# Quantile aggregation on a graph: the last group turned class by class, the second one-hots at layer 12, degrees coded between exchanges, the first list reordered

**Profile.** One profiled execution on the slowest core, in us unless ns is written; L12 is line 12 of the kernel. 1 busy time (PEld: TensorE's weight loads), 2 busy tenths in 40 slices (PEclk: granted clock), 3 DMA queues, 4 the chain that ended last, 5 costly groups with the idle time before them and its releaser, 6 DMA issues.

```text
span 567.8 us, 10104 instructions
## 1 busy us (share of the span) xinstructions
PE 386.8 (68%) x3141; PEld 252.7 (45%) x3141; DVE 451.9 (80%) x1817; ACT 258.2 (45%) x765; POOL 381.8 (67%) x389
## 2 busy tenths in 40 slices
PE   3586878684045667857993768666983789825986
PEld 1263646453043445443553436353562445622533
DVE  3589989999999498997999588978899939995302
ACT  4556455545045734643364844301363823626151
POOL 5004777787777777877777777778777778777100
PEclk9997677868556779597995689596985689776998
DMA  7975785678211385655125373211136311231002
GB/s 258 265 290 167 170 205 180 195 187 187 51 25 22 27 165 177 212 165 109 22 45 42 24 172 65 62 24 24 24 40 83 22 25 25 42 78 26 7 0 41
DMA packets 56993, 56.14 MB, mean 99 GB/s; under 512 B 41320, under 2 KB 43240, under 8 KB 56936
## 3 DMA queue, kind: packets, MB, share of 16 engines
q1 hardware_dynamic: 29288, 39.96, 22.0%
q0 software_dynamic: 11008, 11.29, 17.6%
q10 hardware_dynamic: 16640, 4.20, 3.3%
HBM read 49.13 MB, written 6.29 MB: 98 GB/s over the span
## 4 chain that ended last, share of the span: by engine, by line
DVE 50%; PE 34%; issue 5%; ACT 5%; DMA 3%; SPq 2%; DVEq 0%; ACTq 0%
DVE arena L828 14%; DVE arena L837 11%; PE ps L1299 8%; DVE onehot L643 6%; PE ps L1239 6%; PE ps L1314 4%; PE ps L1277 3%; PE ps L1321 3%; DMA adj_ring<-in_adj 3%; PE ps L1318 2%; ACT parts L1131 2%; PE ps L1264 2%; DVE top_hot L701 2%; ACT arena L1113 1%; PE ps L1306 1%
## 5 line engine op out<-in xcount | busy, mean ns | idle before, releaser
L589 POOL DMA_INDIRECT arena<-table,nidx x344 | 374.0, 1087 | 145.1 <-issue 104.5
L1299 PE MATMUL ps<-arena,ident 128*128 128x128 f32 (+1 forms) x280 | 79.6, 463 | 79.8 <-ACT arena L1113 79.8
L828 DVE TENSOR_TENSOR arena<-arena 128x128 f32<-128x128 f32 (+1 forms) x416 | 110.3, 310 | 13.8 <-DMA arena<-table,nidx 8.3
L1113 ACT ACTIVATE arena<-arena,wgt 128x64 f32<-128x64 f32 x352 | 85.8, 337 | 61.0 <-DVE arena L837 61.0
L837 DVE TENSOR_TENSOR arena<-arena 128x128 f32<-128x128 f32 (+1 forms) x392 | 103.3, 305 | 1.2
L1299 PEld LDWEIGHTS ps<-arena,ident 128*128 128x128 f32 x280 | 60.8, 286 | 97.6 <-ACT arena L1113 88.3
L1040 ACT ACTIVATE signs<-adj_ring,below 128x1024 f16<-128x1024 f32 x64 | 73.1, 1149 | 12.6 <-DMA adj_ring<-in_adj 12.4
L1227 PE MATMUL ps<-signs,eyes 128*128 128x256 f16 x256 | 50.9, 336 | 0.0
L1239 PE MATMUL ps<-signs,top_hot 128*128 128x256 f16 x256 | 46.8, 368 | 0.0
L1314 PE MATMUL ps<-onehot,parts 128*128 128x512 f16 x112 | 32.9, 440 | 14.7 <-issue 9.2
L1239 PEld LDWEIGHTS ps<-signs,top_hot 128*128 128x128 f16 x256 | 32.9, 131 | 13.5 <-issue 1.8
(11 more groups left out here) (164 smaller groups left out, 530.4 us busy)
## 6 DMA issues: line engine op xcount, KB each, us to landing
adj_ring<-in_adj SPq DMA_DIRECT2D x64, 512.0 KB, 5.0
arena<-table,nidx POOLq DMA_INDIRECT x344, 2.6
table<-xh ACTq DMA_DIRECT2D x8, 256.0 KB, 2.8
h_rows<-xh ACTq DMA_DIRECT2D x8, 256.0 KB, 3.6
xr<-in_x SPq DMA_DIRECT2D x8, 256.0 KB, 6.1
out<-yb SPq DMA_DIRECT2D x6, 256.0 KB, 2.7
out<-yb SPq DMA_DIRECT2D x4, 128.0 KB, 2.1
xh<-in_x SPq DMA_DIRECT2D x1, 256.0 KB, 3.0
```

The costliest lines, as they stand in the source:

```text
L589: pool.indirect_dma_start(out=wires(g, k)[:, s, r * len(GROUPS[g]) + i, :], out_offset=None, in_=tables[b][:, :], in_offset=bass.IndirectO ...
L828: mins.append(note(nc.vector.tensor_tensor(G[:, mn, :, :], G[:, sa, :, :], G[:, sb_, :, :], ALU.min)))
L1113: last = act.activation(col, col, ACT.Copy, scale=wgt[:, b % NB, r0 + t, r:r + 1])
L1299: last = nc.tensor.matmul(bank[:, fill:fill + n, :], ident[:, :], G[:, where[r], :, :], start=first and r == 0, stop=False, skip_group_che ...
```

**Starting point.**

| | before |
|---|---|
| time, median of 3 runs | 570.58 us (567.85 to 571.2) |
| the profiled execution | 569.54 us, span 567.8 us |
| granted TensorE clock, mean | 0.789 of full |
| GpSimd busy | 381.8 us (67%), 344 gathers 374.0 us |
| VectorE busy | 451.9 us (80%) |
| TensorE busy | 386.8 us (68%) |
| ScalarE busy | 258.2 us (45%) |

**Reference program.**

```python
def _weighted_nanquantile_agg(x, valid):
    vals = jnp.where(valid[..., None], x[:, None, :, :], big)
    sv = jnp.sort(vals, axis=2)
    ...
    for tau, wt in zip(TAUS, QWEIGHTS):          # 0.25, 0.5, 0.75
        pos = jnp.clip(tau * (mf - 1.0), 0.0)
        ...
        q = gather(lo) * (1.0 - frac) + gather(hi) * frac
        agg = agg + wt * q
    ...

    ...
    adj_d = _dilate_adj(adj, mask)
    agg = _weighted_nanquantile_agg(x, adj_d > 0)
    out = (1.0 + EPS_GIN) * x + agg
    h = jax.nn.relu(jnp.einsum('bnc,ch->bnh', out, W1) + b1)
    y = jnp.einsum('bnh,ho->bno', h, W2) + b2
    return y * mask[..., None].astype(dtp)
h = jnp.maximum(_layernorm(x, axis=-1), 0.0)
x = x + _L0_gnn_ref(h, adj, nodemask, ...)
```

**Patch.** Five things. The last group's classes 1, 2, 3, 4 and 5 each end a chunk (before, 2, 3 and 5). The second finished batch's one-hots are made behind layer 12 of class 0's network instead of layer 6. Where a list follows a sort, its degrees are coded, counted and its last pairs folded at class 3 of that sort. In the list, the top one-hots come before the residual and before the last pairs' maxima; for batch 0 three of four pairs are folded and read before the degrees, the ring's four slots are loaded at once, the bulk of x is loaded four tiles later, the standard deviation is taken halfway through the signs, and batch 1's statistics stand behind list 0. A pair of tiles is folded with one matmul per quarter, 512 columns wide, instead of two.

```diff
@@ -82,6 +82,7 @@
     HT = T // 2
     PAIRS = T // 2
     UNITS = PAIRS + 2
+    EARLY = PAIRS - 1
     DEG = 18
     TOPS = 16
     RANKS = 12
@@ -130,7 +131,7 @@
 
 
     CUTS = {g: (2, 5) for g in range(len(GROUPS))}
-    CUTS[len(GROUPS) - 1] = (2, 3, 5)
+    CUTS[len(GROUPS) - 1] = (1, 2, 3, 4, 5)
     chunks, columns = {}, {}
     n_chunk = 0
     for g in range(len(GROUPS)):
@@ -146,6 +147,8 @@
         assert fill == 0
     chunks_through = {g: max(chunks[g, k][0] for k in range(NK)) + 1 for g in range(len(GROUPS))}
     LATE = len(GROUPS) - 1
+
+    CODED = 3
     GC = T * max(len(bs) for bs in GROUPS)
 
 
...
@@ -455,8 +458,8 @@
                 sp.dma_start(adj_ring[:, c % NRING, :, :],
                              adj_t[:, c * CH:(c + 1) * CH, :]).then_inc(adj_in[c % NRING], 16)
 
-            load_adj(0)
-            load_adj(1)
+            for c in range(NRING):
+                load_adj(c)
             sp.dma_start(mask8[:, :], nodemask.rearrange("b (t p) -> (b t) p", p=P)).then_inc(small_in, 16)
             sp.dma_start(w1s[0:C, :], W1).then_inc(small_in, 16)
             sp.dma_start(w1s[C:2 * C, :], W1).then_inc(small_in, 16)
@@ -484,8 +487,8 @@
                 sp.dma_start(out_t[:, b * T + half * HT:b * T + (half + 1) * HT, :],
                              yb[:, n % NY, cut, :]).then_inc(out_done[n % NY], 16)
 
-            for c in range(2, NT // CH):
-                if c == T // CH:
+            for c in range(NRING, NT // CH):
+                if c == T // CH + NRING:
                     sp.wait_ge(x_in, 16)
                     sp.dma_start(xh[:, T:NT, :], x_t[:, T:NT, :]).then_inc(x_in, 16)
                 if c == (NT - T // 2) // CH:
...
...
@@ -655,9 +658,19 @@
                                                                ALU.add, ALU.mult))
                 dve.wait_ge(*last)
 
-            def list_rows(b):
+            def top_entries(b, i):
+                u = unit_no(b, i)
+                dve.wait_ge(folded, u + 1)
+                note(nc.vector.max(ent[:, 2 * i, :], fold_ps[:, u % 2, 0, :]))
+                return note(nc.vector.max(ent[:, 2 * i + 1, :], fold_ps[:, u % 2, 1, :]), fold_free)
+
+            def code_degrees(b):
+
                 s = b % 2
                 cut = slice(b * T, (b + 1) * T)
+                if b == 0:
+                    for i in range(EARLY):
+                        top_entries(b, i)
                 dve.wait_ge(signed, (b + 1) * T)
                 step(nc.vector.tensor_scalar(accc[:, :], acc[:, cut], float(2 * (DEG - 1) - N), None, ALU.min))
                 shape = [P, T, DEG]
@@ -673,14 +686,14 @@
                 note(nc.vector.tensor_copy(recm[:, s, :, R_DEG], accc[:, :]), rec_ready)
                 note(nc.vector.tensor_copy(recm[:, s, :, R_MASK], mask[:, cut]), rec_ready)
 
-                def top_entries(i):
-                    u = unit_no(b, i)
-                    dve.wait_ge(folded, u + 1)
-                    note(nc.vector.max(ent[:, 2 * i, :], fold_ps[:, u % 2, 0, :]))
-                    return note(nc.vector.max(ent[:, 2 * i + 1, :], fold_ps[:, u % 2, 1, :]), fold_free)
-
-                for i in range(PAIRS // 2):
-                    top_entries(i)
+                if b >= 1:
+                    for i in range(PAIRS // 2):
+                        top_entries(b, i)
+                return hot_made
+
+            def list_rows(b, hot_made):
+                s = b % 2
+                cut = slice(b * T, (b + 1) * T)
                 dve.wait_ge(*hot_made)
                 dve.wait_ge(counted, b + 1)
                 step(nc.vector.tensor_tensor(ptmp[:, :, :], dcol[:, :, :], pos_ps, ALU.mult))
@@ -689,17 +702,17 @@
                 hot_user_done(dve, use)
                 for t in range(T):
                     hot = make_hot(use, t, posd[:, t:t + 1])
+                dve.wait_ge(*hot)
+                for q in range(FOLD):
+                    note(nc.vector.tensor_scalar(top_hot[:, q, :, :], onehot[:, :, 0:P], float(512 << q), None,
+                                                 ALU.mult), top_hot_ready)
+                for i in range(EARLY if b == 0 else PAIRS // 2, PAIRS):
+                    last_ent = top_entries(b, i)
                 dve.wait_ge(high_ready, b + 1)
                 if b >= 1:
                     dve.wait_ge(mid_ready, b)
                 note(nc.vector.scalar_tensor_tensor(res[:, :, :], xh[:, cut, :], UP, recm[:, s, :, R_H:RW],
                                                     ALU.mult, ALU.subtract), res_ready)
-                for i in range(PAIRS // 2, PAIRS):
-                    last_ent = top_entries(i)
-                dve.wait_ge(*hot)
-                for q in range(FOLD):
-                    note(nc.vector.tensor_scalar(top_hot[:, q, :, :], onehot[:, :, 0:P], float(512 << q), None,
-                                                 ALU.mult), top_hot_ready)
                 dve.wait_ge(*last_ent)
                 unfold(ent[:, :, :], ent_int[:, :, :], ent_key[:, :, :], [ent_bit[:, q, :, :] for q in range(FOLD)],
                        [cand[:, :, q, :] for q in range(FOLD)])
@@ -710,7 +723,7 @@
                 dve.wait_ge(res_ready, b + 1)
                 note(nc.vector.tensor_tensor(h_low[:, s, :, 1, :], res[:, :, :], h_low[:, s, :, 0, :], ALU.subtract),
                      low_ready)
-                if b + 1 < B:
+                if 0 < b < B - 1:
                     dve.wait_ge(low_ready, b + 1)
                     statistics(b + 1)
 
@@ -991,14 +1004,17 @@
             note(nc.vector.tensor_copy(maskr[:, :], mask8[:, :]), mask_float)
             scale_and_shift(0)
             dve.wait_ge(consts_made, CONSTS)
-            unweighted = []
-            for kind, i in STEPS:
+            unweighted, coded = [], {}
+            for n, (kind, i) in enumerate(STEPS):
                 if kind == "list":
-                    list_rows(i)
+                    list_rows(i, coded[i] if i in coded else code_degrees(i))
                     for b in unweighted:
                         weights(b)
                     list_top(i)
                     list_sorted(i)
+                    if i == 0:
+                        dve.wait_ge(low_ready, 1)
+                        statistics(1)
                     unweighted = [i]
                     if i + 1 < B:
                         scale_and_shift(i + 1)
@@ -1010,9 +1026,11 @@
                     dve.wait_ge(flag_sum, 1)
                     note(nc.vector.tensor_scalar(taken[:, :], flag_ps, 0.0, None, ALU.is_gt), flag_ready)
                 for k in range(NK):
+                    if k == CODED and n + 1 < len(STEPS) and STEPS[n + 1][0] == "list":
+                        coded[STEPS[n + 1][1]] = code_degrees(STEPS[n + 1][1])
                     if k == 0 and back:
                         back_order(back[0])
-                        sort_class(i, k, lambda: back_order(back[1]), 6)
+                        sort_class(i, k, lambda: back_order(back[1]), 12)
                     else:
                         sort_class(i, k)
                     for b in unweighted:
@@ -1045,10 +1063,13 @@
                     for i in range(a, z):
                         sign(b * T + i)
 
-            def normalise(b):
+            def deviations(b):
                 cut = slice(b * T, (b + 1) * T)
                 act.wait_ge(var_ready, b + 1)
                 act.activation(var[:, cut], var[:, cut], ACT.Sqrt).then_inc(std_ready, 1)
+
+            def normalise(b):
+                cut = slice(b * T, (b + 1) * T)
                 act.wait_ge(shift_ready, b + 1)
                 for i in range(T):
                     t = b * T + i
@@ -1172,7 +1193,9 @@
 
             act.wait_ge(below_made, 2)
             act.activation(root[:, :], root[:, :], ACT.Sqrt)
-            signs_of(0, 0, T)
+            signs_of(0, 0, T // 2)
+            deviations(0)
+            signs_of(0, T // 2, T)
             normalise(0)
             high_part(0)
             act.wait_ge(consts_made, CONSTS)
@@ -1186,6 +1209,7 @@
                     own_values(i)
                     signs_of(i + 1, 6, T)
                     if i + 1 < B:
+                        deviations(i + 1)
                         normalise(i + 1)
                         high_part(i + 1)
                     tents(i)
@@ -1219,21 +1243,21 @@
                 u = unit_no(b, i)
                 if u >= 2:
                     pe.wait_ge(fold_free, u - 1)
-                for s in range(2):
-                    t = b * T + 2 * i + s
-                    pe.wait_ge(signed, t + 1)
-                    nc.tensor.matmul(fold_ps[:, u % 2, s, :], ones_h[0:2, :], key_rows[:, :], start=True, stop=False)
-                    for q in range(FOLD):
-                        last = nc.tensor.matmul(fold_ps[:, u % 2, s, :], eyes[:, q, :],
-                                                signs[:, t % NSIGN, q * NF:(q + 1) * NF],
-                                                start=False, stop=q == FOLD - 1)
```

(41 more changed lines are left out.)

**Effect.** Run time went down by 3.2%.

The changed kernel takes 550.32 us (median of 4 runs, 549.67 to 551.74) against 569.22 us for the kernel before beside it: a ratio of 0.9677, 95% interval 0.9623 to 0.9731. The profiled execution took 550.27 us, its span is 548.5 us, 19.3 us under the 567.8 of before; the mean granted TensorE clock is 0.798 against 0.789.

A forecast was written before the change was run, and what follows sets the result against it. The prediction took the kernel as bound by GpSimd's gathers from the first list to the last class; 570.6 - 4 (gathers' start) - 12 (tail) = 554.6, forecast 554 us, range 546 to 562.

The forecast's parts named there:

- VectorE only arrives earlier at gathers that come no sooner: VectorE's waits for one-hots (17.9 us) and counted degrees: removing them buys little, counted as nothing.
- The gathers' start, 4 us: First list: top one-hots 1.9 us sooner, signs about 1.5, statistics about 0.5; gathers start 4 us sooner.
- The whole gather stream moves with it: GpSimd's 344 gathers, 478.5 us with gaps (49.4 to 527.9), all shift with the 4 us earlier start.
- The tail, 12 us: Last group's end: classes 0 and 1 turned earlier, last turning near 538 not 548.3, one tile saves 2 us; together 12.
- The slower end: Split round trips in series, TensorE at half clock, last group's weighing late: 12 us more tail, 583 us; slower 0.02.

**Why the prediction was right in its total and wrong in its reason.**

The forecast was 554 us in a range of 546 to 562, and 550.3 us was measured. It took the gathers on GpSimd for the bound from the first list to the last class, counted 4 us for their earlier start and 12 us for the tail (the stretch behind the gathers, in which the last group is summed and turned), and nothing for VectorE's saved waits.

**The main cause.** The kernel before was bound by VectorE up to the last group's class 2, and by what follows on ScalarE and TensorE from there. Its gathers were ahead of VectorE, though by little: with only the list part of the change (its order, the earlier loads and the folds of two tiles at once), they ended 10.7 us sooner and the kernel took 569.28 us, ratio 1.001 (0.9979 to 1.0042). What held VectorE back was that it made the second finished batch's one-hots behind layer 6 and stood still until TensorE had turned the first batch with the one-hots that the new ones overwrite, 17.9 us in three waits, 9.9 of them in the last group. Moving them behind layer 12 is worth 10.7 us (563.34 to 552.68 us, measured in the changed kernel with the coding put back in both). VectorE then runs into the gathers, and only then does their earlier end count. Put in one after another, the list part gives 0, the chunks 5.9 us (569.28 to 563.34), the one-hots 10.7 (to 552.68) and the coding 2.4 (to 550.32, hardly clear of the noise).

**"VectorE only arrives earlier at gathers that come no sooner": failed.** This is the step that was wrong. It was argued from GpSimd's waits, one before the first gather and 0.3 us between all others. Such an engine is never starved, but that does not say that anybody waits for it. The lines that would have said so were VectorE's own: 8.3 us of waits for gathered rows in 568 us, all of them behind class 2 of the last group. The 6.3 us before class 4 cost nothing either, because TensorE was still turning classes 0 to 2 until 536. The profile's page of the kernel before says the same in its chain of work that ended last, by engine, where GpSimd (POOL) does not appear. Below it is the line of the changed kernel with the first gather held back:

```profile
DVE 50%; PE 34%; issue 5%; ACT 5%; DMA 3%; SPq 2%; DVEq 0%; ACTq 0%
```

```profile
POOL 60%; issue 18%; PE 10%; DVE 6%; DMA 2%; ACT 2%; POOLq 2%; SPq 0%; DVEq 0%; ACTq 0%
```

POOL is absent from this line in the three kernels whose VectorE enters class 2 without a wait, and present in the five whose VectorE waits there (23% in the changed kernel). With one-hots and coding put back, the change loses 13.0 of its 18.9 us, and VectorE waits for no row at all. With the list put back in its old order and the rest of the change kept, the gathers end at 528.4 us, no sooner than before (527.9), and yet the kernel takes 559.28 instead of 569.22 us: class 2 starts 5.7 us sooner and the stretch behind it is 3.7 us shorter.

**The gathers' start, 4 us: right in size, conditional in worth.** They start 3.7 us sooner. Alone that gave nothing; on top of the other parts the list's order and loads give 9.0 us (559.28 to 550.32 us), by the earlier start and by shorter gathers together. Holding the first gather back by 12.0 us in the changed kernel cost 12.65 us, so there each microsecond counts in full.

**"The whole gather stream moves with it", at 478.5 us: the stream got shorter.** It takes 473.2 us, 5.3 less. The seven gathers that run mostly beside the top one-hots, one for each later list, account for 4.4 of these: what they take above 1.0 us each came to 5.3 us together before and to 0.85 us after. With the list in its old order in the changed kernel it was 4.1 us, in the five other kernels with the new order 0.6 to 0.8 us (with six such gathers where the first was held back). That the new order of the list does it is shown; why is not.

**The tail, 12 us: over-sized.** Turning class by class is worth 4.2 us (554.47 to 550.32 us), and 5.9 us where VectorE is late (569.28 to 563.34 us). Counted from the last exchange to the end it looks like more, 35.5 to 25.2 us, and this is how the 12 came about. But most of that is TensorE's backlog, which also shrinks when class 2 comes sooner: in the changed kernel with the old three chunks it is already 30.8 us from the last exchange (522.3) to the end (553.1). Beside that kernel, turning classes 0 and 1 ahead does cut the turning behind class 2's splits from 13.5 to 5.9 us. But class 4 as a chunk of its own adds splits and a turning in series: from the end of class 3's turning to the start of the last one it is 8.0 us instead of 3.9. And class 3's turning takes 5.8 us instead of 4.4; behind the short idle gaps for the splits the granted clock was 0.50, the lower level of 1.2 GHz, from 518.0 to 520.9.

**The slower end**, with more splits in series and second one-hots so late that the last group's weighing slips, did not come. The splits in series and part of the lower clock did, as just told, but they took only part of the gain. With the one-hots at layer 12 TensorE waited 1.6 us for them in the last group, and ScalarE still weighed that group's class 2 from 499.1 instead of 514.2.

Added up for the profiled spans: class 2 starts 15.1 us sooner and the stretch behind it is 4.2 us shorter, together 19.3 us. The forecast had 12 us for the stretch, 7.8 too many, and 4 us for the start of class 2, 11.1 too few. That the total came close, with these two errors in opposite directions, is luck.

**What to carry to other kernels.**

An engine that is busy without a gap is a bound only if someone waits for it: look for the consumer's waits, and for the last of them behind which no other engine still has a backlog. The profile's chain of work that ended last is a quick test: here the busy engine was missing from it as long as it was not the bound. When two streams run nearly level, a part that speeds up one is worth nothing alone and its full amount beside the other, so judge such parts in pairs. To tell which stream sets the end, change the timing of one by a known amount: gathers that ended 10.7 us sooner were worth nothing in the kernel before, and 12.0 us of delay cost 12.65 us in the changed one.

**What the runs showed of the hardware.**

The shortest gathers on GpSimd took 1.0 us and the longest 2.45. Among the seven gathers that run mostly beside the 16-bit top one-hots of VectorE the time went with the place where the gather started. In the kernel before, the three that started 0.2 us behind the start of these one-hots took 2.08 or 2.09 us, and of the four that started 0.1 us ahead of it three took 1.65 to 1.73 us and one 0.99. In the changed kernel the three that started with them took 1.00 us, the three that started 0.4 us behind 1.24 and the one 0.75 us behind 1.13. First before, then after:

```profile
116.27 1.41 DVE L701 TENSOR_SCALAR top_hot<-onehot 128x1024 f16<-128x1024 f16 x4
116.50 2.09 POOL L589 DMA_INDIRECT arena<-table,nidx  x1 [0.30 <-issue]
```

```profile
115.13 1.00 POOL L592 DMA_INDIRECT arena<-table,nidx  x1 [0.30 <-issue]
115.14 1.55 DVE L707 TENSOR_SCALAR top_hot<-onehot 128x1024 f16<-128x1024 f16 x4
116.44 1.12 POOL L592 DMA_INDIRECT arena<-table,nidx  x1 [0.31 <-issue]
```

Over all 344 gathers the time above 1.0 us each is 30.1 us in both kernels with the old order of the list and 24.0 to 26.0 us in the six with the new one. The Trainium skill, "GPSIMD Engine Reference", section "Key points", says that GpSimd shares its SBUF interfaces with VectorE, with contention from VectorE instructions in a 2-port perf mode or with two SBUF inputs. The gathers of up to 2.09 us beside these one-hots would fit that, but no run here took the one-hots away or showed their mode, so that this sharing is the reason was not shown.
